# A transformer layer on one core: when GpSimd makes its constants, and a new order of the side work

### What is the reference?

```python
x = hidden                                        # 2 x 1024 tokens, D = 128
# 16 query heads, 4 key heads, head size 8; keys and values of the first go through a latent of 32
y = x + global_latent_attn(rmsnorm(x, norm1_w))   # causal over all 1024 keys
y = y + local_gqa_attn(rmsnorm(y, norm2_w))       # causal, window of 32
x = layernorm(x + y)
# quantize: round(W / mean|W|), clipped to -1, 0, 1
h = relu(x @ quantize(W1).T + b1)                 # 512 wide
x = layernorm(x + h @ quantize(W2).T + b2)
```

### What does the change do?

Five things. GpSimd makes its constants for the values of batch two and those of local attention after the masks of the first chunk and XA.L0, no longer at the start. The ternary weights' arithmetic (GM, TW) and transposes (T1, T2) stand later, beside fills of the second chunk. The first unread products are ten (8 and 2) where they were four. The two local fills of chunk one stand before the second half of chunk three's global fills, no longer after it. And the chains F0, F1, L2 and L3 are interleaved anew on all engines (the lists of ScalarE and SyncE, changed likewise, are left out here).

```diff
 ORDER = {
     "pe": """
-        I.4 WD X.G0 WU P0.G0 P1.G0 X.G1 D.23 K.G0 Q0.G0 Q1.G0 P0.G1 P1.G1 D.4 s s a s a s a s K.G1 a s Q0.G1 s a Q1.G1 a s GM
-        a s a s T1 a s T2 a s X.G2 a s a W.L0 s a s P0.G2 a s a s P1.G2 a s a s X.L0 a s a s a s a s P0.L0 a s P1.L0 a s s a a
-        s a K.G2 s a s Q0.G2 a s Q1.G2 a s a s a s a s a s a s X.G3 a s K.L0 s P0.G3 a s P1.G3 a s a Q0.L0 s a a s W.L1 a s
-        X.L1 a s a s K.G3 s a Q0.G3 s Q1.G3 a s P0.L1 a s P1.L1 a s s a s W.L2 a s a W.F0 s a a s a a s a K.L1 s a s Q0.L1 s a
-        a s X.F0 a s X.L2 a s P0.L2 a s H0.F0 s a a s a H1.F0 s a H2.F0 s a H3.F0 s a Y0.F0 s a Y1.F0 s a Y2.F0 s Y3.F0 a s a
-        s P1.L2 a s a s a s a K.L2 a Q0.L2 W.L3a W.F1 s W.L3b X.L3a s a X.F1 P0.L3a X.L3b a H0.F1 P0.L3b H1.F1 H2.F1 H3.F1
-        W.F2a Y0.F1 Y1.F1 K.L3a Y2.F1 Q0.L3a Y3.F1 s K.L3b Q0.L3b W.F2b a X.F2a s W.F3a a H0.F2a X.F2b H1.F2a H2.F2a H0.F2b
-        H3.F2a W.F3b H1.F2b Y0.F2a H2.F2b Y1.F2a X.F3a H3.F2b X.F3b Y0.F2b Y1.F2b H0.F3a H0.F3b H1.F3a H1.F3b H2.F3a H2.F3b
+        I.8 WD X.G0 WU I.2 P0.G0 P1.G0 X.G1 D.23 K.G0 Q0.G0 Q1.G0 P0.G1 P1.G1 D.4 s s a s a s a s K.G1 a s Q0.G1 s a Q1.G1 a s
+        a s a s X.G2 a s P0.G2 a s P1.G2 a s a GM s a s a s W.L0 a s X.L0 a s a s a s a s a s a s K.G2 s a P0.L0 s a s P1.L0 a
+        s a a s a Q0.G2 s a s T1 a s T2 a s Q1.G2 a s a s a s a s X.G3 a s K.L0 s P0.G3 a s P1.G3 a s a Q0.L0 s a a s W.L1 a s
+        X.L1 a s a s K.G3 s a Q0.G3 s Q1.G3 a s a P0.L1 s a s P1.L1 a s s a a s a a s a W.F0 s a K.L1 s a Q0.L1 s a s W.L2 s a
+        a s X.L2 s a s a X.F0 s a P0.L2 s a s H0.F0 s a H1.F0 s a a s W.F1 a s a a s H2.F0 a s a H3.F0 s a Y0.F0 s Y1.F0 a s
+        Y2.F0 a s Y3.F0 a s P1.L2 a X.F1 a H0.F1 H1.F1 H2.F1 H3.F1 W.L3a W.L3b Y0.F1 X.L3a Y1.F1 P0.L3a Y2.F1 Y3.F1 K.L2 Q0.L2
+        X.L3b P0.L3b s K.L3a s a Q0.L3a K.L3b a Q0.L3b s W.F2a W.F2b s a X.F2a X.F2b a H0.F2b W.F3a H1.F2b H0.F2a H2.F2b
+        H1.F2a W.F3b H3.F2b H2.F2a Y0.F2b H3.F2a X.F3a Y1.F2b Y0.F2a Y1.F2a X.F3b H0.F3a H0.F3b H1.F3a H1.F3b H2.F3a H2.F3b
         H3.F3a H3.F3b Y0.F3a Y0.F3b Y1.F3a Y1.F3b
         """,
...
     "dve": """
         WDE WQ.0 WUE R0.G0 R1.G0 N1.G0 N2.G0 N3.G0 N4.G0 M.G1 Q1E.G0 R0.G1 R1.G1 WQ.1 HR N1.G1 N2.G1 N3.G1 KE.G1 N4.G1 M.G2 u
-        Q1E.G1 TW T1E T2E u T.L0 WE.L0 M.L0 R0.G2 R1.G2 R0.L0 N1.G2 R1.L0 u N2.G2 N3.G2 N4.G2 KE.G2 M.G3 Q0E.G2 Q1E.G2 N1.L0
-        N2.L0 N3.L0 KE.L0 R0.G3 u R1.G3 T.L1 QX.L0 QY.L0 N1.G3 WE.L1 u N2.G3 M.L1 N3.G3 KE.G3 N4.G3 Q0E.G3 Q1E.G3 R0.L1 u
-        R1.L1 u T.L2 u WE.L2 T.F0 M.L2 WE.F0 N1.L1 A1.F0 N2.L1 N3.L1 B1.F0 KE.L1 QX.L1 QY.L1 R0.L2 u H0E.F0 H1E.F0 H3E.F0
-        A2.F0 R1.L2 B2.F0 N1.L2 u N2.L2 u N3.L2 u T.L3a T.F1 WE.L3a T.L3b M.L3a WE.F1 A1.F1 WE.L3b M.L3b B1.F1 u R0.L3a u
-        R0.L3b N1.L3a T.F2a H3E.F1 N2.L3a WE.F2a N3.L3a N1.L3b A1.F2a N2.L3b B1.F2a N3.L3b A2.F1 T.F2b KE.L3b B2.F1 u WE.F2b
-        T.F3a A1.F2b B1.F2b u WE.F3a T.F3b A1.F3a WE.F3b A1.F3b B1.F3a B1.F3b A2.F2a B2.F2a A2.F2b H2E.F3a B2.F2b A2.F3a
-        A2.F3b B2.F3a B2.F3b
+        Q1E.G1 R0.G2 u R1.G2 T.L0 TW WE.L0 M.L0 N1.G2 N2.G2 N3.G2 N4.G2 M.G3 KE.G2 R0.L0 u R1.L0 Q0E.G2 T1E T2E Q1E.G2 N1.L0
+        N2.L0 N3.L0 KE.L0 R0.G3 u R1.G3 T.L1 QX.L0 QY.L0 N1.G3 WE.L1 u N2.G3 M.L1 N3.G3 KE.G3 N4.G3 Q0E.G3 Q1E.G3 u R0.L1 u
+        R1.L1 u T.L2 T.F0 N1.L1 N2.L1 WE.F0 N3.L1 A1.F0 QX.L1 QY.L1 WE.L2 M.L2 B1.F0 u R0.L2 u H0E.F0 u T.F1 WE.F1 A1.F1 B1.F1
+        H2E.F0 A2.F0 R1.L2 B2.F0 u N1.L2 T.L3a T.L3b H3E.F1 WE.L3a WE.L3b N2.L2 M.L3a N3.L2 R0.L3a A2.F1 M.L3b N1.L3a B2.F1
+        QY.L2 N2.L3a R0.L3b N3.L3a KE.L3a N1.L3b N2.L3b u N3.L3b u T.F2a T.F2b WE.F2a WE.F2b A1.F2a A1.F2b B1.F2a B1.F2b u
+        T.F3a u WE.F3a T.F3b A1.F3a WE.F3b B1.F3a A1.F3b B1.F3b A2.F2b A2.F2a B2.F2b B2.F2a A2.F3a A2.F3b B2.F3a B2.F3b
         """,
     "pool": """
-        LC VS.G0 m m m m m m m m VS.G1 m m m m m m m m m m m m XA.L0 m m m m m m m m m m VS.G2 m m m m m m m m m VS.L0 m m m m
-        m m m m m m m m m XA.L1 m m m VS.G3 m m m m m XA.L2 VS.L1 XB.F0 m m m m m m m m m m m m m m m m m m m m VS.L2 XA.L3a
-        XA.L3b XB.F1 VS.L3a VS.L3b XB.F2a XB.F2b XB.F3a XB.F3b
+        VS.G0 m m m m m m m m VS.G1 m m m m m m m m m m m m XA.L0 LC m m m m m m VS.G2 m m m m m m m m m m m m m VS.L0 m m m m
+        m m m m m m m m m XA.L1 m m m VS.G3 m m m m m VS.L1 m m m m XA.L2 m m m m m XB.F0 m XB.F1 m m m m m m m m m m XA.L3a
+        XA.L3b VS.L2 VS.L3a VS.L3b XB.F2a XB.F2b XB.F3a XB.F3b
         """,
...
 FILL_UNITS = """
     c0p0 c0p0 c0p0 c0p0 c0p0 c0p1 c0p1 c0p1 c0p1 c0p1 c1p0 c1p0 c1p0 c1p0 c1p0 c1p0 c1p0 c1p0 c1p0 c1p0 c1p0 c1p0 c1p0
     c1p1 c1p1 c1p1 c1p1 c1p1 c1p1 c1p1 c1p1 c1p1 c1p1 c1p1 c1p1 c1p1 c2p0 c2p0 c2p0 c2p0 c2p0 c2p1 c2p1 c2p1 c2p1 c2p1
-    l0t0 l0t1 c3p0 c3p0 c3p0 c3p0 c3p0 c3p0 c3p0 c3p0 c3p0 c3p0 c3p0 c3p0 c3p0 c3p1 c3p1 c3p1 c3p1 c3p1 c3p1 c3p1 c3p1
-    c3p1 c3p1 c3p1 c3p1 c3p1 l1t0 l1t1 l2t0 l2t1 l3t0 l3t1
+    l0t0 l0t1 c3p0 c3p0 c3p0 c3p0 c3p0 c3p0 c3p0 c3p0 c3p0 c3p0 c3p0 c3p0 c3p0 l1t0 l1t1 c3p1 c3p1 c3p1 c3p1 c3p1 c3p1
+    c3p1 c3p1 c3p1 c3p1 c3p1 c3p1 c3p1 l2t0 l2t1 l3t0 l3t1
     """
...
@@ -475,14 +474,16 @@
             link(nc.gpsimd.memset(ident[:, :], 0.0))
             nc.gpsimd.affine_select(out=ident[:, :], in_=ident[:, :], compare_op=ALU.not_equal, fill=1.0,
                                     base=0, pattern=[[-1, P]], channel_multiplier=1).then_inc(ident_made, 1)
-            for b in range(BATCH):
+            nc.gpsimd.memset(ones[:, :], 1.0).then_inc(consts, 1)
+
+            def global_values(b):
                 for v in (v_even, v_odd):
                     ins = nc.gpsimd.memset(v[b][:, :, :, :], 0.0)
                 link(ins)
                 for v, col in ((v_even, HD), (v_odd, 2 * HD + HD)):
-                    ins = nc.gpsimd.memset(v[b][:, :, :, col:col + 1], 1.0)
-                if b == 0:
-                    nc.gpsimd.memset(ones[:, :], 1.0).then_inc(consts, 1)
+                    nc.gpsimd.memset(v[b][:, :, :, col:col + 1], 1.0)
+
+            global_values(0)
 
             def local_constants():
                 nc.gpsimd.memset(one_hot[:, :], 0.0)
@@ -520,6 +521,7 @@
                 kind = stage_of(token)
                 chain = token.split(".")[-1]
                 if kind == "LC":
+                    global_values(1)
                     local_constants()
                 elif kind == "m":
                     s = next(step_of_mask)

```

More of the change, by code:

```diff
@@ L49 @@
         XE.G0 M.G0 XE.G1 SQ0.G0 SQ1.G0 GN.G0 KE.G0 Q0E.G0 QA.G0 WS SQ0.G1 e e e e SQ1.G1 e e GN.G1 e e e e e Q0E.G1 e e e e e
-        e e e e e e e e XE.G2 e e e e e e e e e e e e e e e e SQ1.G2 e e e e XE.L0 e e SQ0.G2 e e GN.G2 e e e e SQ1.L0 e e e e
+        e e e e XE.G2 e e e e SQ0.G2 e e e e e e e e SQ1.G2 e e e e e e e e GN.G2 e e e e XE.L0 e e e e e e e e e e SQ1.L0 e e
         e e e e e e e e e e SQ0.L0 e e e e GN.L0 e e XE.G3 e e e e SQ0.G3 e e e e e e SQ1.G3 e e GN.G3 e e e e XE.L1 e e e e e
[L52 to L56, removed]
+        e e e e e e e SQ0.L1 e e e e SQ1.L1 e e GN.L1 e e e e KE.L1 e e e e e e e e G1.F0 e e e e XE.L2 e e XE.F0 e e e e e e
+        e e H1E.F0 e e SQ0.L2 e e e G1.F1 e e e e e H3E.F0 e e e e e e e e e e G2.F0 XE.F1 SQ1.L2 H0E.F1 H1E.F1 H2E.F1 GN.L2
+        XE.L3a SQ0.L3a G2.F1 KE.L2 QX.L2 GN.L3a XE.L3b e e SQ0.L3b GN.L3b e e QX.L3a KE.L3b QY.L3a QX.L3b QY.L3b e e G1.F2a
+        G1.F2b e e XE.F2a XE.F2b H0E.F2b H1E.F2b H0E.F2a H2E.F2b H1E.F2a G1.F3a H3E.F2b H2E.F2a H3E.F2a G1.F3b XE.F3a XE.F3b
+        G2.F2b H0E.F3a H0E.F3b G2.F2a H1E.F3a H1E.F3b H2E.F3a H2E.F3b H3E.F3a H3E.F3b G2.F3a G2.F3b
         """,
@@ L72 @@
+        XA.L3b VS.L2 VS.L3a VS.L3b XB.F2a XB.F2b XB.F3a XB.F3b
         """,
     "sp": """
-        KD.G0 QD0.G0 QD1.G0 KD.G1 QD0.G1 QD1.G1 MD KD.G2 QD0.G2 QD1.G2 SH.L0 KD.G3 QD0.G3 QD1.G3 SH.L1 ST.F0 SH.L2 SH.L3a
-        SH.L3b ST.F1 ST.F2a ST.F2b ST.F3a ST.F3b
+        KD.G0 QD0.G0 QD1.G0 KD.G1 QD0.G1 QD1.G1 MD KD.G2 QD0.G2 QD1.G2 SH.L0 KD.G3 QD0.G3 QD1.G3 SH.L1 ST.F0 SH.L2 ST.F1
+        SH.L3a SH.L3b ST.F2b ST.F2a ST.F3a ST.F3b
         """,
```

### What does the profiler show before the change?

One profiled execution on the slowest core, in us unless ns is written; L12 is line 12 of the kernel. 1 busy time (PEld: TensorE's weight loads), 2 busy tenths in 40 slices (PEclk: granted clock), 3 DMA queues, 4 the chain that ended last, 5 costly groups with the idle time before them and its releaser, 6 DMA issues.

```text
span 260.3 us, 6528 instructions
## 1 busy us (share of the span) xinstructions
PE 216.1 (83%) x2455; PEld 117.8 (45%) x2455; DVE 163.5 (63%) x523; ACT 194.1 (75%) x282; POOL 90.4 (35%) x196
## 2 busy tenths in 40 slices
PE   5965875999877977798897989999987789759890
PEld 3953242443233323344554334324455565647780
DVE  1786397156209813789959882511378989988845
ACT  4226888399999999898879999998787564575441
POOL 8810376302151115865900186100265130701200
PEclk9998599599999999999999999999999999999997
DMA  6507016100000170100161010000001100020011
GB/s 167 155 15 191 0 42 147 37 3 0 0 3 0 35 169 0 29 16 3 42 142 25 0 39 3 1 3 0 3 13 30 43 4 4 25 57 3 0 45 40
DMA packets 12352, 9.95 MB, mean 38 GB/s; under 512 B 3648, under 2 KB 9280, under 8 KB 12320
## 3 DMA queue, kind: packets, MB, share of 16 engines
q1 hardware_dynamic: 11728, 9.18, 14.6%
q10 hardware_dynamic: 592, 0.34, 0.5%
HBM read 2.09 MB, written 1.05 MB: 12 GB/s over the span
## 4 chain that ended last, share of the span: by engine, by line
PE 55%; ACT 15%; DVE 13%; issue 10%; POOL 3%; DMA 2%; SPq 1%; ACTq 1%; DVEq 0%
PE ps L1059 19%; ACT probs L663 13%; PE ps L1027 8%; PE ps L1155 5%; PE ps L1147 5%; PE ps L1066 4%; PE ps L1138 3%; PE ps L1123 3%; PE ps L1019 3%; PE ps L1055 2%; POOL probs L534 2%; DMA q_stack<-turned_q 1%; DMA w_raw_g<-in_L_attn_g_wq 1%; DVE acc_t L751 1%; PE ps L1011 1%
## 5 line engine op out<-in xcount | busy, mean ns | idle before, releaser
L663 ACT ACTIVATE probs<-ps 128x1024 f32<-128x1024 f32 x160 | 153.0, 1030 | 26.1 <-PE ps L1027 16.2
L534 POOL TENSOR_SCALAR_AFFINE_SELECT probs<-probs 128x256 f32<-128x256 f32 (+1 forms) x112 | 50.5, 469 | 81.3 <-ACT probs L663 80.3
L1059 PE MATMUL ps<-probs,v_even 128*32 128x512 f32 (+3 forms) x384 | 41.0, 515 | 9.5 <-POOL probs L534 5.4
L1027 PE MATMUL ps<-q_stack,k_stack_g 32*128 32x512 f32 (+3 forms) x384 | 37.9, 427 | 7.6 <-ACT probs L663 5.6
L1059 PE MATMUL ps<-probs,v_odd 128*32 128x512 f32 (+3 forms) x384 | 40.7, 512 | 2.1 <-POOL probs L534 1.6
L1027 PEld LDWEIGHTS ps<-q_stack,k_stack_g 32*128 32x128 f32 x384 | 17.3, 192 | 48.5 <-ACT probs L663 41.5
L808 DVE COPY v_raw<-ps 128x64 f32<-128x64 f32 x16 | 3.5, 221 | 27.7 <-PE ps L1123 27.7
L1059 PEld LDWEIGHTS ps<-probs,v_even 128*32 128x32 f32 x384 | 9.3, 111 | 21.7 <-ACT probs L663 13.7
L1059 PEld LDWEIGHTS ps<-probs,v_odd 128*32 128x32 f32 x384 | 10.2, 111 | 15.8 <-issue 9.9
L1155 PEld LDWEIGHTS ps<-w2q,h_t 128*128 128x128 f32 x128 | 15.3, 191 | 3.8 <-issue 2.9
L1155 PE MATMUL ps<-w2q,h_t 128*128 128x128 f32 x128 | 16.7, 280 | 0.2 <-ACT h_t L619 0.2
(11 more groups left out here) (129 smaller groups left out, 341.9 us busy)
## 6 DMA issues: line engine op xcount, KB each, us to landing
q_stack<-turned_q SPq DMA_DIRECT2D x30, 128.0 KB, 2.4
x<-in_L_attn_hidden SPq DMA_DIRECT2D x4, 256.0 KB, 4.1
k_stack_g<-turned_k SPq DMA_DIRECT2D x8, 128.0 KB, 2.4
v_shift<-v_turn SPq DMA_DIRECT2D x3, 192.0 KB, 2.4
out<-x SPq DMA_DIRECT2D x2, 256.0 KB, 2.5
out<-x SPq DMA_DIRECT2D x4, 128.0 KB, 1.8
w1n<-in_L_ffn_W SPq DMA_DIRECT2D x1, 256.0 KB, 2.8
w2n<-in_L_ffn_W SPq DMA_DIRECT2D x1, 256.0 KB, 3.0
```

The costliest lines, as they stand in the source:

```text
L534: ins = nc.gpsimd.affine_select(out=blk, in_=blk, compare_op=ALU.is_ge, fill=0.0, base=0, pattern=[[0, len(run)], [1, P]], channel_multipl ...
L663: nc.scalar.activation(probs[step % RING][:, :, :], ps[:, bank:bank + 2, :], ACT.Exp, scale=SCALE)\
L1027: ins = nc.tensor.matmul(ps[:, banks[g], at:at + width], k[rows[g], kt * P:(kt + 1) * P], q[rows[g], 2 * unit.part + h, q0:q0 + width], st ...
L1059: ins = nc.tensor.matmul(ps[rows, unit.bank, q0:q0 + width], (v_even, v_odd)[h][b][:, kt, g, :], p[:, g % 2, at:at + width], start=first a ...
```

### What were the times without the change?

| of the kernel before | |
|---|---|
| median of 3 runs | 261.25 us (260.65 to 263.0) |
| the profiled execution | 262.02 us, span 260.3 us |
| busy over the span | TensorE 83%, ScalarE 75%, VectorE 63%, GpSimd 35% |
| exp on ScalarE | 160, busy 153.0 us, 1030 ns each |
| 40 to 60 us | ScalarE busy 14.05 of 20 us, granted clock 0.83 |
| 60 to 100 us | ScalarE busy 39.33 of 40 us, granted clock 1.00 |
| 45.5 to 51.5 us | granted clock 0.50, TensorE busy 5.95 of 6 us |
| 51.5 to 58 us | granted clock 0.97 |
| XA.L0 on GpSimd | starts at 58.87 us, takes 1.37 us |
| chain that ended last | TensorE 55%, ScalarE 15%, VectorE 13%, issue 10%, GpSimd 3% |

### Faster or slower?

Change in run time: +1.7%.

The changed kernel takes 266.25 us (median of 4 runs, 265.1 to 267.68) against 262.03 us before (4 runs, 260.65 to 263.0): a ratio of 1.017, with a 95% interval from 1.009 to 1.024. It became slower by some 4.2 us, where 256.2 us was forecast. The profiled execution took 265.1 us, with a span of 263.3 us (before: 262.02 and 260.3).

The account below looks back on a forecast made before the run. ScalarE's exp was taken to set the pace between 60 and 100 us, with losses at the start, around 45 us and behind the last global fill. Sum: 261.25 - 0.9 - 3.7 + 2.5 - 3 = 256.2 us, range 251.5 to 261.5 us.

Parts of the forecast that it names:

- The tail: Behind chunk three's last values: local fills moved forward and T.L3 moved up should save about 3 us of a 7.7 us gap.
- the front: Start and stretch around 45 us together: 4.6 us gained before chunk one's first mask, from 0.9 and 3.7 us.
- the constants: GpSimd's constants behind XA.L0 end near 70 us, masks wanted near 65 us: 5 us delay, half hidden, plus 2.5 us.
- The start: First chain: VectorE's 128x4 operation takes 1.06 us beside GpSimd's constants, 0.15 us elsewhere; about 0.9 us come off.
- Around 45 us: Ternary arithmetic moved from beside the first chunk's masks: 2.25 us mask wait and 1.5 us slow clock, 3.7 us off.
- the lead of the scores hides about half: At chunk one's first masks: of the 5 us delay by the constants about half is hidden, leaving plus 2.5 us.
- The way to slower that I named: Masks held up 5 us, TensorE's clock halved another 6 us, tail gains nothing: about 263.5 us; slower by over 1% 0.12.

### Why was the prediction wrong?

The forecast was 256.2 us, some 2% faster; the kernel takes 266.25 us against 262.03 us, 1.7% slower. The main cause of the loss is where GpSimd's constants stand. With that one step moved ahead of the sum of the residuals of chunk zero, and nothing else, the changed kernel's ratio to the kernel before goes from 1.017 to 1.000: 4.4 us. A second cause is the new tail, which is all that stands behind the preparation of chunk three's global attention. On the kernel before it alone measured a ratio of 1.013; put back in the kernel with the constants moved, the old tail brought 1.000 to 0.991. So the tail costs 2.3 to 3.5 us. The gain of the front, which is all ahead of that, measured with the constants out of the way and the old tail, is 0.9%, about 2.3 us, and does not pay for both.

The error of the forecast is shared out otherwise. The tail, booked as a gain of 3 us, is off by 5.3 to 6.5 us and is the largest part; the front, booked with 4.6 us, is off by 2.3 us, and the constants, booked with a loss of 2.5 us, by 1.9 us.

- *The start, 0.9 us forecast.* The mechanism was right: in the three traces with the memsets at the start a 128x4 operation of VectorE took 1.06 us beside them, in the six without them 0.17 us. In the changed kernel the first exp came 1.01 us earlier. The Trainium skill states in "GPSIMD Engine Reference", section 8, "Key points", that GpSimd shares its SBUF interfaces with VectorE, and names as contending the instructions of VectorE in a 2-port mode or with two SBUF inputs. That the two get in each other's way the trace agrees with; the operation that was slowed reads one tensor of 128x4, and no row shows in which mode. But it isn't a safe gain: in the changed kernel with the constants moved ahead, whose start is the same, the transfer of queries that the first exp waited for took 4.38 us and not 3.25 us, and the first exp came at 23.93 us. Over all nine traces the exp of fill 8 (a fill is one round of scores, exp and values) starts at 42.41 to 43.54 us without the memsets at the start and at 43.40 to 43.68 us with them.
- *Around 45 us, 3.7 us forecast.* This was a step that failed: I took off the whole 2.25 us of TensorE's wait for a mask, and 1.5 us for the clock behind it. In the changed kernel the wait for the mask is gone, but the same products then wait 1.34 us for their exp. The low clock went too, and between fills 8 and 10 these two traces differ by 3.55 us. But 1.5 us for the clock was read from one execution. The kernel that took only the new tail, with exactly the old front, had the same wait and then ran at full clock: fills 8 to 12 took it 10.3 us, the kernel before 12.8 us and the changed kernel 10.1 us. So the rearrangement is worth 0.3 us where the clock holds and 2.8 us where it drops. The front as a whole was worth 0.9% in the median, about 2.3 us, not 4.6.
- *The constants, 2.5 us forecast as a loss.* Here the step that failed is "the lead of the scores hides about half". I had the collision and its length: constants to about 70 us, masks wanted at 65 us. The mask was wanted at about 65.2 us (the end of fill 18's first exp) and started at 70.10 us, 4.9 us late. But the lead hid nothing: TensorE's list comes to the values of fill 18; it waited 5.24 us at them, and no scores behind them were started meanwhile; ScalarE had done with its last scores at 68.0 us and stood idle for 5.37 us, and from 71.1 to 74.5 us the granted clock was 0.50. Exp of fill 20 lost 5.5 us. The constants are free if the masks are not early: made late in the kernel before, with nothing else changed, they measured 0.998. The price is of the two changes together, not of either.
- *The tail, 3 us forecast as a gain.* This is the step that failed with the wrong sign: that 7.7 us between chunk three's last values and its projection could be shortened and would come off the end. They were shortened, to 3.6 us. But chunk one's two local fills (its scores and values of local attention) were moved in front of those last values, which now end at 201.85 and not 195.94 us. Work that leaves a gap for a place ahead of it delays the beginning of the gap; I counted only its end. Between two kernels with the same front, one with each tail, the last values came 4.8 us later, the gap was 4.1 us shorter, and the projection came 0.7 us later. That is why the gain did not come. The loss lies mostly behind the projection: from it to the first exp of L3 the three traces with the new tail and nothing else changed in it take 25.5 to 27.0 us, at a mean granted clock of 0.75 to 0.87, the four with the old order there 23.2 to 24.6 us, at 0.93 to 1.00. In the changed kernel TensorE has three waits in this stretch, of 1.97, 3.05 and 1.69 us, and from 217 to 227 us the mean granted clock is 0.67. With the two local fills alone moved forward the kernel before measured 1.019, but 3.8 us of that trace were lost between fills 60 and 66, where TensorE's list did not fit the moved fills; the whole new tail does not have this loss.
- *The way to slower that I named* (masks held up by the whole 5 us, clock at half for another 6 us, F1 ahead of L3 and nothing from the new tail: 263.5 us) came near to what happened. The masks were held up by 4.9 us, the clock was at half for 3.4 us, and the tail was not at nothing but at a loss. That F1's first products stand ahead of L3's projection did not delay it: VectorE transposed its heads up to 205.56 us and it began at 205.48 us. I gave this way too little weight, and my range ended at 261.5 us.

My own first explanation of the tail was wrong too: that L2, prepared 14 us later than before, was missing as filling work. With L2 put forward by 6 us the kernel took 264.71 us, a ratio of 1.007. Which tokens behind the projection cause the waits of TensorE, and how much of the tail's loss each has, stays open.

### What carries over to other kernels?

When a change draws one stage forward and pushes another engine's work back, price the two together: here 9 us of constants were free at one place until the masks behind them were wanted 4 us earlier, and free again (1.000 against 1.017) in the 12 us idle stretch one token ahead. A lead in an in-order queue hides a late operand only until the queue reaches the instruction that wants it. And a gap on the way to the end is not won by work that leaves it for a place ahead of it: here the gap became 4.1 us shorter and began 4.8 us later.

### What did the runs show of the hardware?

The same code does not meet the same clock. The kernel before, and the kernel that takes the changed order only behind the preparation of chunk three, have the same lists up to 120 us and the same wait near 45 us, 2.25 and 2.26 us; the second one's, in TensorE's timeline:

```profile
45.84 1.07 PE L1060 MATMUL ps<-probs,v_even 128*32 128x384 f32 x16 [2.26 <-POOL probs L535]
```

The stretches of time behind it, of the kernel before:

```profile
core 0: us, PE busy (x) PEld busy (x) DVE busy (x) ACT busy (x) POOL busy (x), PEclk, DMA share, GB/s
...
45.50:51.50 6.00, 5.95 (x48) 2.79 (x48) 0.69 (x1) 1.94 (x2) 2.60 (x6) 0.50 0.19 42
```

and of the kernel with the new tail on the old front:

```profile
core 0: us, PE busy (x) PEld busy (x) DVE busy (x) ACT busy (x) POOL busy (x), PEclk, DMA share, GB/s
...
45.50:51.50 6.00, 5.44 (x72) 2.94 (x72) 1.58 (x3) 4.01 (x5) 2.90 (x7) 1.00 0.16 35
```

0.50 in one and 1.00 in the other, and 2.5 us between fills 8 and 12. Two more kernels had this wait (2.27 us each); their granted clock in the same stretch was 0.50 and 0.73. The kernel before, measured 19 times on one chip, had a mean granted clock from 0.956 to 0.987. The Trainium skill says in "TensorE: Matmul & The Clock Gate", section "What's actually happening", of the matmuls at the start of a kernel, that the number of them at the low clock varies from run to run; here a difference of that kind stands behind a wait in the middle. So a clock drop seen in one profile is a chance of the kernel, not a cost to be booked in full.

The other variation is in the transfers between buffers. In the kernel that has the constants moved ahead and L2's preparation put forward in the tail, TensorE waited at chunk three's first scores (its timeline):

```profile
133.94 0.51 PE L1031 MATMUL ps<-q_stack,k_stack_g 32*128 32x512 f32 x4 [1.82 <-DMA q_stack<-turned_q]
```

1.82 us, where the kernel with only the constants moved, and the same lists there, did not wait for it. Four of the nine traces had such a wait (1.56 to 1.82 us); this one lost 3.1 us on the kernel with only the constants moved between fills 46 and 50, the kernel with only the first part of L2's preparation put forward 1.8 us. Behind the wait (133.94 to 138.20 us) the first had a mean granted clock of 0.60, the second (134.50 to 139.00 us) of 1.00. Of the seven kernels of the experiments these are the four measured on two of the chips, and none of the three on the first chip had it; nor had the kernel before and the changed kernel, whose traces' chip is not known here. So whether the wait comes with the chip, in which case the kernel before may have it there too, or with the execution, stays open. Either way, differences of 1% between single traces of this kernel, even far from the edit, can be of this kind.
